# A chunk's products du*B in a scan layer, 8 of 32 of them made by GpSimd

## The edit

In steps 2, 4, 6, 9, 11, 13, 17 and 19 of each chunk, the product du*B is made by GpSimd instead of VectorE. It reads B from SBUF, where a DMA from DRAM puts the broadcast row (a ring of two), and writes to SBUF (a ring of two), three steps ahead of its scan. In these steps TensorE spreads no B, and ScalarE writes the two decays to the two PSUM banks that otherwise hold VectorE's products, each once the scan of the step before on that bank has ended. The scan reads the decay from PSUM and the product from SBUF. The other 24 steps are made as before, with their own count for the semaphores. Three start-up semaphores are merged into others to make room for new ones; that part is left out here.

```diff
@@ -776,7 +776,17 @@
                                   + [(DT0 + i, (19 + i, 1)) for i in range(4)] + [(YT0, (23, 1)), (YT0 + 1, (24, 1))]
                                   + [(GATE0 + i, (25 + i, 1)) for i in range(TB)])}
     PROLOGUE = [g for g in PIECES if g not in OLD and g not in OWN]
-    CRING = 4
+    CRING, BRING = 4, 2
+    POOLED = (2, 4, 6, 9, 11, 13, 17, 19)
+    OWNED = STEPS - len(POOLED)
+    BU_AHEAD = 3
+
+    def pooled(c, k):
+        return c * len(POOLED) + sum(i < k for i in POOLED)
+
+    def owned(c, k):
+        return c * OWNED + (k - sum(i < k for i in POOLED))
+
     SILU_GATE_AT, SILU_AT, LN_AT, READ_AT = 6, 13, 24, 3
     DT_STEPS = (25, 26, 27, 28, 29, 30, 31, 31)
     AHEAD, CARRY_LAG = 3, 1
@@ -823,14 +833,14 @@
         sp_e = m.sb("sp_e", [P, IB, T])
         dt, du = m.sb("dt", [P, 2, IB, T]), m.sb("du", [P, 2, IB, T])
...
+        b_sb, bu = m.sb("b", [P, BRING, T]), m.sb("bu", [P, 2, 2, T])
         c_sb, h, hc = m.sb("c", [P, CRING, T]), m.sb("h", [P, 4, 2, T]), m.sb("hc", [P, HB, 2, T])
         carry = m.sb("carry", [P, 2, STEPS, 2])
         yg, out_sb = m.sb("yg", [P, IB, T]), m.sb("out", [P, 2, 2, C])
-        p_b, p_bu = m.ps("b", [P, 2, T]), m.ps("bu", [P, 2, T])
+        p_b, p_x = m.ps("b", [P, 2, T]), m.ps("x", [P, 2, T])
         p_y, p_w = m.ps("y", [P, 2, T]), m.ps("w", [P, 2, T])
 
-        s_w, s_prep, s_a, s_taps = m.sem("weights"), m.sem("a_exp"), m.sem("a"), m.sem("taps")
-        s_zero = m.sem("zeroed")
+        s_w, s_a, s_taps = m.sem("weights"), m.sem("a"), m.sem("taps")
         s_xn, s_st = ([m.sem(f"{k}{i}") for i in range(2)] for k in ("xn", "stored"))
         s_wk, s_wkf = m.sem("work_group"), m.sem("work_emptied")
         s_xpf, s_silu_gate = m.sem("bc_read"), m.sem("silu_gate")
...
+        s_b = [m.sem(f"b_loaded{i}") for i in range(BRING)]
+        s_dx, s_bp = m.sem("da_in_psum"), m.sem("bu_by_pool")
         s_bu, s_scan, s_carry, s_hc, s_ys = m.sem("bu"), m.sem("scanned"), m.sem("carried"), m.sem("hc"), m.sem("y_added")
         s_yev = m.sem("y_gated")
         block = ctx.enter_context(nc.Block())
@@ -899,9 +911,19 @@
                     sp.wait_ge(s_bc, c * 16 + 16)
                 sp.dma_start(c_sb[:, k % CRING, :], bc[p, k % NS:k % NS + 1, :].broadcast_to([P, T])).then_inc(s_c[k % CRING], 16)
 
+            def load_b(c, p, k):
+
+                i = sum(j < k for j in POOLED)
+                if i >= BRING or not (isinstance(c, int) and c == 0):
+                    sp.wait_ge(s_bp, c * len(POOLED) + (i - BRING + 1))
+                n = NS + k % NS
+                sp.dma_start(b_sb[:, i % BRING, :], bc[p, n:n + 1, :].broadcast_to([P, T])).then_inc(s_b[i % BRING], 16)
+
             def body(c, p, first, last, more):
                 for k in range(STEPS):
                     load_c(c, p, k)
+                    if k + 1 in POOLED:
+                        load_b(c, p, k + 1)
                     if k == 4 and more:
                         sp.wait_ge(s_wk, count(c, 0))
                         load(c + 2, p)
@@ -991,12 +1013,14 @@
                     mm.then_inc(s_wk, 1)
 
             def spread(c, p, k):
-                K = c * STEPS + k
+                if k in POOLED:
+                    return
+                i = owned(0, k)
                 n = k % NS
                 if k == 0:
                     pe.wait_ge(s_parts, c + 1)
-                pe.wait_ge(s_bu, K * 2 + 2)
-                nc.tensor.matmul(p_b[:, k % 2, :], pick_sb[:, n, :], parts[:, p, :], start=True, stop=True).then_inc(s_bb, 1)
+                pe.wait_ge(s_bu, c * (2 * OWNED) + (i * 2 + 2))
+                nc.tensor.matmul(p_b[:, i % 2, :], pick_sb[:, n, :], parts[:, p, :], start=True, stop=True).then_inc(s_bb, 1)
 
             def y_block(tb, j):
                 at = (tb % 2) * 2 * P + j * P
@@ -1115,7 +1139,18 @@
                 act.wait_ge(s_sp1, IB if c is None else c * IB + 2 * IB)
                 nc.scalar.activation(sp_e[:, :, :], sp_e[:, :, :], ACT.Ln, bias=1.0).then_inc(s_softplus, 1)
 
+            def decay_to_psum(c, p, k):
+
+                K = c * STEPS + k
+                for j in range(2):
+                    cb = 2 * (k // NS) + j
+                    act.wait_ge(s_scan, K * 2 + (j + 1))
+                    nc.scalar.activation(p_x[:, j, :], dt[:, p, cb, :], ACT.Exp,
+                                         scale=a_sb[:, cb * NS + k % NS:cb * NS + k % NS + 1]).then_inc(s_dx, 1)
+
             def decay(c, p, k):
+                if k in POOLED:
+                    return
                 K = c * STEPS + k
                 if k % NS == 0:
                     act.wait_ge(s_dt, c * IB + (2 if k == 0 else 4))
@@ -1146,6 +1181,8 @@
                 nc.scalar.copy(keep_now[:, 1 - p:2 - p], keep_sb[:, bass.ds(c + 1, 1)]).then_inc(s_keep, 1)
                 act.wait_ge(s_keep, c + 1)
                 for k in range(STEPS):
+                    if k in POOLED:
+                        decay_to_psum(c, p, k)
                     if k >= CARRY_LAG:
                         carry_on(c, p, k - CARRY_LAG)
                     elif not first:
@@ -1216,23 +1253,34 @@
                                                ).then_inc(s_parts, 1)
 
             def times_b(c, p, k):
+                if k in POOLED:
+                    return
                 K = c * STEPS + k
                 if k % NS == 0:
                     dve.wait_ge(s_du, c * IB + (2 if k == 0 else 4))
                 q = k // NS
-                dve.wait_ge(s_bb, K + 1)
+                dve.wait_ge(s_bb, owned(c, k) + 1)
                 for j in range(2):
                     dve.wait_ge(s_scan, K * 2 + (j + 1))
-                    nc.vector.tensor_tensor(p_bu[:, j, :], du[:, p, 2 * q + j, :], p_b[:, k % 2, :], ALU.mult).then_inc(s_bu, 1)
+                    nc.vector.tensor_tensor(p_x[:, j, :], du[:, p, 2 * q + j, :], p_b[:, owned(0, k) % 2, :], ALU.mult).then_inc(s_bu, 1)
 
             def scan(c, p, k):
                 K = c * STEPS + k
                 dve.wait_ge(s_carry, K + (STEPS - 3))
                 at_least(dve, s_hc, K + -1)
+                if k in POOLED:
+                    i = pooled(0, k)
+                    dve.wait_ge(s_bp, pooled(c, k) + 1)
+                    for j in range(2):
+                        dve.wait_ge(s_dx, c * (2 * len(POOLED)) + (i * 2 + j + 1))
+                        nc.vector.tensor_tensor_scan(h[:, k % 4, j, :], p_x[:, j, :], bu[:, i % 2, j, :], carry[:, p, k, j:j + 1],
+                                                     ALU.mult, ALU.add).then_inc(s_scan, 1)
+                    return
+                i = owned(0, k)
                 for j in range(2):
-                    dve.wait_ge(s_bu, K * 2 + (j + 5))
-                    dve.wait_ge(s_da, K * 2 + (j + 1))
-                    nc.vector.tensor_tensor_scan(h[:, k % 4, j, :], da[:, k % 4, j, :], p_bu[:, j, :], carry[:, p, k, j:j + 1],
+                    dve.wait_ge(s_bu, c * (2 * OWNED) + (i * 2 + j + 5))
+                    dve.wait_ge(s_da, c * (2 * OWNED) + (i * 2 + j + 1))
+                    nc.vector.tensor_tensor_scan(h[:, k % 4, j, :], da[:, k % 4, j, :], p_x[:, j, :], carry[:, p, k, j:j + 1],
                                                  ALU.mult, ALU.add).then_inc(s_scan, 1)
 
             def read_y(c, p, q):
@@ -1272,6 +1320,14 @@
                     pool.wait_ge(s_dt, c * IB + (cb + 1))
                     nc.gpsimd.tensor_tensor(du[:, par, cb, :], dt[:, par, cb, :], u[:, par, cb, :], ALU.mult).then_inc(s_du, 1)
 
+            def times_b(c, p, k):
+
+                i, q = pooled(0, k), k // NS
+                pool.wait_ge(s_du, c * IB + (2 if q == 0 else 4))
+                pool.wait_ge(s_b[i % BRING], c * (16 * len(POOLED) // BRING) + (i // BRING + 1) * 16)
+                nc.gpsimd.tensor_tensor(bu[:, i % 2, :, :], du[:, p, 2 * q:2 * q + 2, :],
+                                        b_sb[:, i % BRING:i % BRING + 1, :].broadcast_to([P, 2, T]), ALU.mult).then_inc(s_bp, 1)
+
             def times_c(c, k):
                 K = c * STEPS + k
                 pool.wait_ge(s_scan, K * 2 + 4)
@@ -1283,10 +1339,17 @@
 
             for i in range(len(DT_STEPS)):
                 dt_step(0, 0, i)
+            for k in POOLED:
+                if k < BU_AHEAD:
+                    times_b(0, 0, k)
 
             def body(c, p, half, first, last):
                 for k in range(STEPS):
                     times_c(c, k)
+                    if k + BU_AHEAD in POOLED:
+                        times_b(c, p, k + BU_AHEAD)
+                    if k + BU_AHEAD - STEPS in POOLED and not last:
+                        times_b(c + 1, 1 - p, k + BU_AHEAD - STEPS)
                     for i, at in enumerate(DT_STEPS):
                         if at == k and not last:
                             dt_step(c + 1, 1 - p, i)
```

(14 more changed lines are left out.)

## The program it belongs to

```python
dt_r, Bm, Cm = jnp.split(ssm_in, [R, R + N], axis=-1)
dt = jax.nn.softplus(dt_r @ W_dt.T + b_dt)
A = -jnp.exp(A_log)
def step(state, inp):
    dt_t, B_t, C_t, u_t = inp
    dA = jnp.exp(dt_t[:, :, None] * A)
    state = dA * state + dt_t[:, :, None] * B_t[:, None, :] * u_t[:, :, None]
    y = jnp.einsum('bin,bn->bi', state, C_t)
    return (state, y)
```

## The kernel as it stood

| | us |
|---|---|
| time, median of 3 (10301.70 to 10307.97) | 10304.88 |
| profiled execution, own time | 10295.24 |
| its span | 10293.2 |
| busy: TensorE matmul | 8935.8 (87%) |
| busy: VectorE | 8475.2 (82%) |
| busy: ScalarE | 5694.6 (55%) |
| busy: GpSimd | 5631.4 (55%) |
| gating product of VectorE (two a chunk), one | 1.21 |

### Its profile

The page is one execution under the profiler, slowest core; times in us unless marked ns, Lnnn a source line. Parts: engine busy times, 40 slices in busy tenths (PEclk is TensorE's granted clock), DMA queues, the critical chain, the costliest instruction groups (busy, mean ns, idle before and its releaser), DMA issues. The chain is left out here.

```text
span 10293.2 us, 147213 instructions
## 1 busy us (share of the span) xinstructions
PE 8935.8 (87%) x39530; PEld 5579.3 (54%) x39634; DVE 8475.2 (82%) x10307; ACT 5694.6 (55%) x10334; POOL 5631.4 (55%) x2804
## 2 busy tenths in 40 slices
PE   8999998888888888888888888888888888888878
PEld 3773776545555555545555555555555555555557
DVE  7007002289999999999999999999999999999976
ACT  1221222366666666666666666666666666666632
POOL 0000000067777666776767677777767776776731
PEclk9999999988888888889888888888888889888799
DMA  0000003422222222222222222222222222222242
GB/s 24 12 33 5 13 14 91 130 70 79 82 80 79 79 79 82 80 79 82 80 79 80 79 81 79 82 79 80 79 79 81 80 80 81 80 80 79 78 134 73
DMA packets 509129, 750.29 MB, mean 73 GB/s; under 512 B 49011, under 2 KB 234327, under 8 KB 507239
## 3 DMA queue, kind: packets, MB, share of 16 engines
q1 hardware_dynamic: 508311, 740.68, 22.9%
HBM read 644.02 MB, written 96.47 MB: 72 GB/s over the span
## 5 line engine op out<-in xcount | busy, mean ns | idle before, releaser
L1281 POOL TENSOR_TENSOR mm_hc<-mm_h,mm_c 128x1024 f32<-128x1024 f32 x2048 | 4831.0, 2360 | 2225.7 <-DVE mm_h L1235 2032.2
L1235 DVE TENSOR_TENSOR_SCAN mm_h<-mm_da,mm_carry,mm_p_bu 128x512 f32<-128x512 f32 x4096 | 5003.2, 1262 | 0.0
L1125 ACT ACTIVATE mm_da<-mm_dt,mm_a 128x512 f32<-128x512 f32 x4096 | 2723.9, 715 | 14.9 <-POOL mm_dt L1270 2.6
L1226 DVE TENSOR_TENSOR mm_p_bu<-mm_du,mm_p_b 128x512 f32<-128x512 f32 x4096 | 2592.7, 677 | 65.9 <-POOL mm_du L1273 40.2
L1018 PE MATMUL mm_p_y<-mm_ident,mm_hc 128*128 128x128 f32 x16384 | 2568.7, 307 | 3.6 <-POOL mm_hc L1281 3.6
L1018 PEld LDWEIGHTS mm_p_y<-mm_ident,mm_hc 128*128 128x128 f32 x16384 | 2039.8, 156 | 513.2 <-issue 477.8
L999 PE MATMUL mm_p_b<-mm_parts,mm_pick 48*128 48x512 bf16 x2048 | 881.0, 430 | 1111.1 <-DVE mm_p_bu L1226 1109.0
L999 PEld LDWEIGHTS mm_p_b<-mm_parts,mm_pick 48*128 48x128 bf16 x2048 | 192.4, 94 | 2502.8 <-DVE mm_p_bu L1226 2073.6
L1131 ACT ACTIVATE mm_carry<-mm_h,mm_keep_now 128x2 f32<-128x2 f32 x2047 | 595.2, 291 | 1313.9 <-DVE mm_h L1235 1312.9
L989 PE MATMUL mm_p_w<-mm_hs,mm_taps 128*128 128x512 f32 x2048 | 962.8, 592 | 0.0
L234 PE MATMUL at_p_all<-at_v,at_probs 128*128 128x257 f32 x4096 | 931.2, 381 | 11.9 <-DVEq L305 11.9
(11 more groups left out here) (225 smaller groups left out, 9062.4 us busy)
## 6 DMA issues: line engine op xcount, KB each, us to landing
mm_c<-bc SPq DMA_DIRECT2D x2048, 256.0 KB, 3.1
xn<-fc_xn SPq DMA_DIRECT2D x256, 128.0 KB, 2.1
mm_xn<-xn SPq DMA_DIRECT2D x64, 512.0 KB, 4.5
mix<-mm_out SPq DMA_DIRECT2D x128, 256.0 KB, 3.4
co_xo<-mix SPq DMA_DIRECT2D x128, 256.0 KB, 2.8
at_xT<-in_xT SPq DMA_DIRECT2D x4, 2048.0 KB, 10.6
at_xnow<-in_x SPq DMA_DIRECT2D x16, 512.0 KB, 4.4
x<-at_out SPq DMA_DIRECT2D x16, 512.0 KB, 3.1
```

Source lines behind the costliest of these rows:

```text
L1125: nc.scalar.activation(da[:, k % 4, j, :], dt[:, p, cb, :], ACT.Exp, scale=a_sb[:, cb * NS + k % NS:cb * NS + k % NS + 1]).then_inc(s_da, 1)
L1226: nc.vector.tensor_tensor(p_bu[:, j, :], du[:, p, 2 * q + j, :], p_b[:, k % 2, :], ALU.mult).then_inc(s_bu, 1)
L1235: nc.vector.tensor_tensor_scan(h[:, k % 4, j, :], da[:, k % 4, j, :], p_bu[:, j, :], carry[:, p, k, j:j + 1], ALU.mult, ALU.add).then_inc( ...
L1281: nc.gpsimd.tensor_tensor(hc[:, k % HB, :, :], h[:, k % 4, :, :], c_sb[:, k % CRING:k % CRING + 1, :].broadcast_to([P, 2, T]), ALU.mult).t ...
```

## Expected

VectorE was taken to pace the scan layer: 8.8 us saved per chunk less 3.8 waited for GpSimd, net 5.0, 320 us over 64 chunks. 10,305 - 320 = 9,985, with small waits 10,000 us, range 9,850 to 10,150.

## On the chip

The kernel now needs 3.4% less time.

The changed kernel took 9950.11 us (median of 4 runs, 9947.12 to 9955.25), the one before 10305.22 beside it. The ratio is 0.9656, 95% interval [0.9639, 0.9673]: 355 us faster, 3.4%. The forecast was 10,000 us in 9,850 to 10,150. The mean granted TensorE clock was 0.894 of full speed in the profiled execution before and 0.890 in that of the changed kernel, so the gain does not come from the clock.

What follows compares the result with a forecast made beforehand.

Steps and rivals of the forecast that it cites:

- The gain of a step: Scan layer, eight steps a chunk: without its products VectorE pays only the scan pair, 2.44 us, saving 1.10 us each, 8.8 per chunk.
- GpSimd's load: Before scan 13: GpSimd's queue needs about 45.5 us, VectorE arrives after 41.7, so about 3.8 of 8.8 us are waited again.
- The later two pooled steps keep their gain: Steps 17 and 19, the last whose product moves to GpSimd: they keep their full saving, with no new wait.
- Decays mostly hidden: Eight steps: ScalarE's exponentials (0.715 us) start once the scan before frees the bank; half a pair, 1.22 us, mostly hides them.
- loads in time: Broadcast loads of B land in about 3.1 us, while GpSimd has 4.7 us of its own products between issue and use.
- The forecast net of 5.0 us a chunk: Whole chunk: 8.8 us saved less about 3.8 waited again, 320 us in 64 chunks.
- The strongest way to end slower: Eight steps: late ScalarE exposes both exponentials, 11.4 us against 8.8 saved, about 10,475 us; any slower outcome had chance 0.07.

## Looking back

### Why the prediction was right, and where a step of it missed

The main cause of the outcome is that VectorE sets the pace of the scan layer and no longer makes 8 of 32 products in each of the 64 chunks. A step without its product takes 2.36 us in place of 3.54 where nothing else waits. The chunk went from 120.54 to 115.09 us, and 64 x 5.45 us are 349 of the measured 355 us. With the kernel before left as it was, but for VectorE making only 8 of the 512 columns of these products, the same steps fell from 3.54 to 2.80 us (2.98 in step 11) and the kernel to 9945.32 us, with nothing more for GpSimd to do. So the time is VectorE's to give.

- **The gain of a step was under-sized.** The prediction took 1.10 us, 3.54 less the 2.44 that a pair of scans lasts. Scans overlap a little at their ends: from one pair to the next it is 2.36 us, so the gain is 1.18 a step and 9.44 a chunk, not 8.8.
- **GpSimd's load gives part of it back: the mechanism was right, the size too large.** The forecast was 3.8 us a chunk: GpSimd's queue would let scan 13 start 45.5 us after the last scan of the chunk before, and VectorE would be there after 41.7. Measured are 45.0 us, and 42.1 with GpSimd's products cut to 8 columns, so 3.0 us. The wait is longest in step 13 (3.40 us in place of 2.36). VectorE's recorded idle before the eight steps' scans is 182.5 us in all, of which about 162 us, 2.5 a chunk, were for GpSimd's product. With GpSimd's products cut to 8 columns the kernel took 9792.02 us, 158 less. GpSimd's time costs at least that, since in that run another wait came up, of 2.0 us in step 17: ScalarE writes the decays of that step only after it has copied a block of output, for which TensorE was late.
- **"The later two pooled steps keep their gain" failed, for step 19.** Step 17 took 2.47 us, but step 19 went from 8.18 to 8.52. Its scan comes behind the split of B into bf16 parts, and a cast in it, from SBUF to SBUF, went from 1.33 to 2.96 us (median). It ends 0.28 us behind the end of a GpSimd instruction, and where it met one before the change, it now meets two in a row in most chunks. That cost 1.5 us a chunk, 97 us in all, and was no term of the sum. With that part of B kept in PSUM, so that the cast reads PSUM and no operation there has two inputs in SBUF, step 19 fell to 6.35 us and the kernel to 9800.89.
- **Decays mostly hidden, loads in time: right.** The waits for decays are about 0.2 us a chunk (the trace's own count of 0.8 holds 0.6 in step 11, where GpSimd's product ended last), and GpSimd never waited for B.
- **A term that helped was missed.** The gating product in step 3 waits 0.7 us less for TensorE. TensorE makes no spreads of B for steps 2 and 4 there, of 0.43 us each, and it no longer sits idle for VectorE's product of step 0 before the first of them, 2.2 us a chunk before the change. With VectorE's products shrunk and the spreads kept, 1.6 us of this idle time stayed, and the gating products' wait grew from 48.9 to 83.2 us in all. So the traces speak for the spreads, but no run took them out alone.

The forecast net of 5.0 us a chunk thus met 5.45 because the misses (+0.6, +0.7, +0.7 against -1.5) nearly cancel: that the number came this close is in part luck. The strongest way to end slower that the prediction named, ScalarE late with both of its exponentials in each of the eight steps, did not happen. The real danger was another. With the decays left in SBUF, the scan has both inputs there, takes 2.43 us in place of 1.26, and the kernel took 10893.45 us, 5.7% slower than before. The prediction did not price where the scan's two inputs lie.

The Trainium skill, page SBUF — State Buffer, section Who interferes with whom, says that a VectorE instruction with two SBUF inputs contends with a GpSimd instruction that reads SBUF, and that a cast can enter a mode that does so too. By both parts of that rule the runs agree: the scans with both inputs in SBUF took 2.43 us in place of 1.26, and the cast takes 0.68 us out of PSUM and 2.82 us, in the mean, out of SBUF. In the run that replaced the cast alone, the next operation, with two SBUF inputs, took over the hold and went from 0.744 to 2.196 us.

### What to carry to other kernels

Work that goes from a full engine to a half-empty one gains what the step gets shorter from start to start, less what the second engine's queue falls behind in its densest stretch; count that stretch, not the mean load. Look at each VectorE operation that casts in SBUF or reads two inputs from SBUF: what it costs depends on whether GpSimd works at that moment. The last product of the split, with two inputs in SBUF, took 0.744 us where GpSimd stood idle, and 2.196 us once it started during a GpSimd instruction. With an input in PSUM the scans and this product kept 1.26 and 0.74 us. When such an operation is replaced, look at its neighbour, which may take over the hold. And when one wait is taken away, look for the next one behind it, and follow it through an engine that works in order: here it was TensorE's, seen only as a wait for ScalarE. Where a view names an engine for a wait, compare the end of its work with the start of what waited.

### What the runs showed of the hardware that was not expected

- One cast of 48 x 512 float32 to bf16 in SBUF takes 418 ns when GpSimd is idle (the first of each kernel), 1325 ns at the median under the old GpSimd load and 2961 ns under the new. In the chunk shown it began at 6077.84, and outlasted two GpSimd instructions in a row (4.67 us, until 6080.54), though the first of them should have ended near 6078.2.
- The hold goes both ways: with scans reading both inputs from SBUF, GpSimd's product with B grew from 2.367 to 2.874 us.
- Two VectorE products of 8 columns still take 0.29 us, and the scan behind them waits another 0.15 us: 0.44 us of the 1.18 us that two of 512 columns cost.
